# A quarter of the decay-matrix product on GpSimd, and a tanh written to PSUM, in a Mamba-2 scan

## What was changed

GpSimd multiplies the last of the four blocks of each step (head 1, second sequence), after VectorE has done the other three; TensorE waits for both before the scan. The tanh of x is written over the PSUM bank that held the projection of x, in place of a tile in SBUF, and the projection two steps later waits until that tanh has been used.

```diff
-        th = sb("th", [P, TG])
+        mat_last = sem("mat_last")
...
+            def last_matrix(n):
+                pool.wait_ge(exp_done, n + 1)
+                pool.tensor_tensor(mat[:, n % 3, 1, TRI:2 * TRI], mat[:, n % 3, 1, TRI:2 * TRI],
+                                   cbm[:, n // NCT * BG + 1, :], ALU.mult).then_inc(mat_last, 1)
+
+            last_matrix(0)
             for n in range(N):
                 if n % NCT == 1 and n > 1:
                     root(n // NCT - 1)
+                if n + 1 < N:
+                    pool.wait_ge(mat_done, HPT * (n + 2))
+                    last_matrix(n + 1)
                 if n < N - 1:
                     product(n)
...
             def tanh_x(n):
                 act.wait_ge(conv_step, (n + 1) * CONV)
-                if n >= 1:
-                    act.wait_ge(x_silu, n)
-                act.activation(th[:], xc[:, n % 2, :], ACT.Tanh).then_inc(x_tanh, 1)
+                act.activation(ps_x[n % 2][:, :], xc[:, n % 2, :], ACT.Tanh).then_inc(x_tanh, 1)
...
             def matrices(n):
-                for h in range(HPT):
-
-                    dve.tensor_tensor(mat[:, u, h, :], mat[:, u, h, :],
-                                      cbm[:, g * BG:(g + 1) * BG, :].rearrange("p b t -> p (b t)"), ALU.mult)\
-                        .then_inc(mat_done, 1)
+                dve.tensor_tensor(mat[:, u, 0, :], mat[:, u, 0, :],
+                                  cbm[:, g * BG:(g + 1) * BG, :].rearrange("p b t -> p (b t)"), ALU.mult)\
+                    .then_inc(mat_done, 1)
+                dve.tensor_tensor(mat[:, u, 1, 0:TRI], mat[:, u, 1, 0:TRI], cbm[:, g * BG, :], ALU.mult)\
+                    .then_inc(mat_done, 1)
...
-                dve.scalar_tensor_tensor(out=xs[:, n % 2, :], in0=th[:], scalar=1.0, in1=xc[:, n % 2, :],
+                dve.scalar_tensor_tensor(out=xs[:, n % 2, :], in0=ps_x[n % 2][:, :], scalar=1.0, in1=xc[:, n % 2, :],
...
             def x_proj(n):
                 if n >= 2:
-                    pe.wait_ge(conv_step, (n - 1) * CONV)
+                    pe.wait_ge(x_silu, n - 1)
...
             def scan(n):
                 pe.wait_ge(mat_done, (n + 1) * HPT)
+                pe.wait_ge(mat_last, n + 1)
```

More of the change, by code:

```diff
@@ L883, in context_keys @@
                 if p < 2:
-                    pe.wait_ge(conv_step, (N - 1 + p) * CONV)
+                    pe.wait_ge(x_silu, N - 1 + p)
                 elif p == 2:
```

## The computation

```python
proj = hidden_states @ W_in.T                     # z, xBC, dt
xBC = silu(causal depthwise conv of xBC + conv_b) # x, B, C
dt = softplus(dt + dt_bias);  A = -exp(A_log)
...
Lmat = jnp.exp(_segsum(dA))                       # decay from step s to step l, lower triangle
Y_diag = einsum('bclhn,bcshn,bhcls,bcshp->bclhp', C_c, B_c, Lmat, x_dt)
... # states carried between chunks give Y_off
y = Y_diag + Y_off + D_param * x
g = y * silu(z)
gn = g * rsqrt(mean(g * g) + EPS) * norm_w
return gn @ W_out.T
```

## Where the time went without the edit

| what | value |
|---|---|
| time, median of 3 runs | 1717.1 us (1716.67 to 1723.58) |
| profiled execution, own time | 1731.19 us |
| span of the profiled execution | 1729.4 us |
| TensorE (PE) busy | 1614.9 us, 93% |
| VectorE (DVE) busy | 1311.0 us, 76% |
| ScalarE (ACT) busy | 1222.5 us, 71% |
| GpSimd (POOL) busy | 601.3 us, 35% |
| matrices times `cbm` on VectorE, L740, 256 instructions | 232.5 us, 950 ns each |
| tanh of x on ScalarE, L680, 87 of them from 300 to 880 us | 54.8 us, 630 ns each |

### Its profile

The page is one execution under the profiler, slowest core; times in us unless marked ns, Lnnn a source line. Parts: engine busy times, 40 slices in busy tenths (PEclk is TensorE's granted clock), DMA queues, the critical chain, the costliest instruction groups (busy, mean ns, idle before and its releaser), DMA issues. The chain is left out here.

```text
span 1729.4 us, 28895 instructions
## 1 busy us (share of the span) xinstructions
PE 1614.9 (93%) x9892; PEld 1289.2 (75%) x9892; DVE 1311.0 (76%) x2048; ACT 1222.5 (71%) x2531; POOL 601.3 (35%) x469
## 2 busy tenths in 40 slices
PE   4479999999999999999999999999968999999989
PEld 3257777777777777777777677777757889999868
DVE  7859999999999999999999756765557533333345
ACT  5669999999999999999999566665524333444321
POOL 1413343434343434343433321111112563336450
PEclk9679999999999999999999999999979999999989
DMA  8956444444444444444442100000132323222221
GB/s 309 393 212 246 162 155 170 148 163 154 170 149 162 155 170 150 169 147 171 148 170 98 55 1 1 1 1 1 47 105 84 127 103 110 93 91 96 79 86 43
DMA packets 74268, 220.30 MB, mean 127 GB/s; under 512 B 8848, under 2 KB 29584, under 8 KB 72464
## 3 DMA queue, kind: packets, MB, share of 16 engines
q1 hardware_dynamic: 68464, 192.38, 31.1%
q0 software_dynamic: 5664, 26.09, 4.3%
HBM read 184.62 MB, written 33.82 MB: 126 GB/s over the span
## 5 line engine op out<-in xcount | busy, mean ns | idle before, releaser
L607 POOL TENSOR_TENSOR m_gT<-m_gy,m_zs 128x512 f32<-128x512 f32 x128 | 166.7, 1302 | 537.5 <-DVE m_gy L769 537.5
L728 DVE SCALAR_TENSOR_TENSOR m_xc<-banks,k_cw,m_xc 128x510 f32<-128x510 f32 (+2 forms) x384 | 285.4, 743 | 21.1 <-ACT m_xc L647 12.1
L868 PE MATMUL m_ps_out<-k_won,m_gT 128*128 128x256 f32 x1024 | 242.3, 379 | 3.6 <-POOL m_gT L607 2.0
L825 PE MATMUL banks<-pair_hi,m_wxz 128*128 128x512 f32 x680 | 243.8, 409 | 0.5 <-DMA m_wxz<-w_split 0.5
L740 DVE TENSOR_TENSOR m_mat<-m_mat,k_cbm 128x768 f32<-128x768 f32 x256 | 232.5, 950 | 2.0 <-ACT m_mat L668 2.0
L868 PEld LDWEIGHTS m_ps_out<-k_won,m_gT 128*128 128x128 f32 x1024 | 193.6, 189 | 36.6 <-POOL m_gT L607 3.3
L856 PE MATMUL m_ps_y<-m_mat,m_xdt 128*64 128x256 f32 (+1 forms) x2048 | 194.7, 332 | 0.0
L668 ACT ACTIVATE m_mat<-m_mat 128x1536 f32<-128x1536 f32 x128 | 188.5, 1473 | 0.1
L856 PEld LDWEIGHTS m_ps_y<-m_mat,m_xdt 128*64 128x64 f32 x2048 | 126.8, 136 | 80.0 <-issue 42.3
L659 ACT ACTIVATE m_mat<-m_a_all,k_cum 128x256 f32<-128x256 f32 x340 | 170.7, 502 | 0.0
L618 POOL TENSOR_TENSOR m_g_sum<-m_g_sum,m_g_sq 128x512 f32<-128x512 f32 x124 | 163.2, 1316 | 5.2 <-ACT m_g_sq L674 5.1
(11 more groups left out here) (305 smaller groups left out, 3695.9 us busy)
## 6 DMA issues: line engine op xcount, KB each, us to landing
m_wxz<-w_split SPq DMA_DIRECT2D x85, 512.0 KB, 3.3
m_a_all<-a_by_head SPq DMA_DIRECT2D x85, 512.0 KB, 4.3
k_w_first<-w_split SPq DMA_DIRECT2D x43, 512.0 KB, 3.4
k_a_first<-a_by_head SPq DMA_DIRECT2D x43, 512.0 KB, 4.3
w_split<-p_w_hl SPq DMA_DIRECT2D x16, 1024.0 KB, 9.9
raw<-in_w_gate_up POOLq DMA_DIRECT2D x9, 1280.0 KB, 6.8
raw<-in_w_xz SPq DMA_DIRECT2D x16, 512.0 KB, 7.9
raw<-in_w_down POOLq DMA_DIRECT2D x9, 640.0 KB, 7.9
```

The source lines that it names most:

```text
L607: pool.tensor_tensor(gT[:, n % 2, :], gy[:, n % 2, :], zs[:, n % 2, :], ALU.mult).then_inc(g_done, 1)
L728: dve.scalar_tensor_tensor(out=out[:, :, k:], in0=ps[:, :, 0:SEQ - k], scalar=cw[:, c, TAPS - 1 - k:TAPS - k], in1=out[:, :, k:], op0=ALU. ...
L825: last = pe.matmul(ps[:, :], w, a, start=m == 0, stop=m == len(terms) - 1)
L868: last = pe.matmul(ps_out[:, q * HID:(q + 1) * HID], gT[:, n % 2, q * P:(q + 1) * P], won[:, c, :], start=c == 0 and q % 2 == 0, stop=c == ...
```

## Expected

TensorE's own matmuls were taken to bound the scan step. Up to 2.4 us at the turns and perhaps 1 us at the fill, roughly offset by one more wait, left a little: 1716 us, between 1709 and 1724.

## Timing with the edit

Change in run time: -0.24%.

The changed kernel takes 1714.74 us (median of 18 runs, 1712.8 to 1720.86), the kernel before 1719.1 us (median of 18, 1716.19 to 1723.58). The ratio is 0.9976, 95% interval 0.9966 to 0.9986. That is 4.1 us less (0.0024 x 1719), between 2.4 and 5.8 us.

The account below looks back on a forecast made before the run.

Parts of the forecast that it names:

- The time forecast: Whole kernel: 1716 us, between 1709 and 1724, with chance 0.80 of staying within 0.5%.
- That TensorE limits the step: Scan stage: TensorE limits the 6.58 us step by its own matmuls, having waited 2.4 us in 580 us.
- What VectorE loses: Scan steps: one block of four goes, about 0.45 us a step, 58 us in all, none on TensorE's path.
- What GpSimd gains: Scan steps: 384 columns more, estimated 1.0 us, for some 3.6 of 6.57 us, before its next product is due.
- What comes back at the turns: Three turns between token groups in the scan: up to 2.4 us of TensorE's waits come back.
- the fill: Fill of the pipeline: perhaps 1 us comes back.
- a wait that held nothing: ScalarE's tanh of x: moving its 0.63 us output to PSUM drops a wait that cost no time.
- The idle time ahead of the tanh: ScalarE: 17.7 us over 87 steps, ended by VectorE's convolution, shrinks without freeing TensorE.
- the price of the fourth wait ahead of the scan: TensorE's queue before each scan: one more wait, set roughly equal to the gains at turns and fill.
- The sum: Whole kernel: up to 2.4 us at turns plus perhaps 1 us at the fill, against one more wait; a little left.
- the strongest way to the other side: Before each scan: the fourth wait isn't hidden, costing TensorE some 0.08 us a step, 10 us in all, ending at 1727 us.

## Looking back

### Why the prediction was right

**The main cause of the measured 4.1 us.** TensorE sets the step of the scan at 6.57 us before and after, and only places where TensorE was waiting got shorter. The change took 1.74 us from the three turns between token groups and 0.40 us from the last step, 2.1 us in all, where TensorE had waited for VectorE. Another 0.73 us came off among the first ten steps, where TensorE had waited 0.88 us for a load of weights that landed 1.1 us sooner in the trace after; no run shows that the change brought this. Together that is 2.89 us between the second and the last scan, within the interval of the times, 2.4 to 5.8 us. The rest up to 4.1 us can't be placed in a single trace.

**The time forecast was helped by luck.** 1716 us lies 1.3 us above the measured 1714.74, but it was worked out from a base of 1717.1 us, the median of three runs, and the median of 18 is 1719.1. The gain forecast was 1.1 us, and the measured one 4.1: the low base hid most of that gap. Forecast and measured change both lie well within 0.5%.

**That TensorE limits the step, though three engines looked full.** Right, and shown. The waits told it: TensorE waited 2.4 us in 580, against busy shares of 97.8% and 98.1% of the others. With two of the twelve projection matmuls left out, the step fell to 6.41 us in the kernel before and to 6.33 us with the change. So VectorE had stood 0.16 us a step under TensorE's limit already, and nothing of the 52 us taken from it could show in the usual steps: most of them turned into idle time ahead of the first instruction that uses a scan's output, 55.3 us against 8.5 before, waiting for TensorE.

**What VectorE loses.** The forecast was 0.45 us a step, a quarter of 1.82 us, 58 us in all. Measured: 0.40 us and 52 us. Half the columns don't cost half the time: 768 columns take 949 ns and 384 take 551 ns. By the Trainium skill, "VectorE: DVE Perf Modes", section "The TRN2 errata — SBUF-src ops pay a fixed extra latency per instruction", a float32 add of two tensors of N columns takes (N + 151) / 0.96 ns. Worked out for these products, that is an estimate of 957 and 557 ns; the trace agrees within 1.2%. A part cut off an instruction therefore gives back less than its share of the columns.

**What GpSimd gains.** Forecast 1.0 us for 384 columns and 3.6 us of work a step; measured 1014 ns, and 312.88 us busy in 580 us, 54%, 3.5 us a step. It was never in the way in the usual step: its block is done 5.6 us ahead of the scan that reads it.

**What comes back at the turns.** Forecast: up to 2.4 us at the turns and perhaps 1 us at the fill. Measured: 1.74 us at the turns, where 1.2 us of recorded waits are still left, and 0.40 us in the last step, which had not been named. The fill gave 0.05 us up to the second scan; the 0.73 us behind it goes with the weight load, and meets the forecast by luck as far as is known. The cause at the turns was told in part. One part is VectorE's shorter list: with the quarter moved alone the turns fell from 15.20 to 14.86 us. The other is a clash between VectorE and GpSimd that the prediction did not see: in the kernel before, the SiLU of x at a turn took 1.77 us in place of 0.68, behind a sum on GpSimd. Moving the tanh to PSUM was called a change of an output and of a wait that held nothing; in truth it takes one of the SiLU's two SBUF inputs away, and gives 0.14 us a turn by itself and 0.24 us on top of the quarter. The idle time ahead of the tanh was also read too simply: of the 17.7 us only 8.0 were laid to VectorE's convolution; after, they are 16.2 and 6.2 us.

**The step that failed: the price of the fourth wait ahead of the scan.** The sum set it roughly equal to the gains of up to 3.4 us, with about 1 us left (1717.1 to 1716 us), and the strongest way to the other side gave it 0.08 us a step, a figure for which no row stood. It costs nothing that can be seen: the usual step is 6.57 us with three waits and with four, and TensorE's weight load ahead of the scan sat idle for 42.3 us in 127 places before and for 42.5 us in as many after. Without that term the forecast's own gains come close to the 2.89 us found in the scan.

**What stays open.** Why the weights came sooner among the first ten steps. Their load is issued behind 3.8 MB of loads for the next phase. It landed 11.1 us after its issue before, 10.0 after, 11.0 with the quarter moved alone and 10.3 with the tanh moved alone; TensorE's weight load waited for it 1.12, 0, 1.01 and 0.29 us, and TensorE's steps there lost 1.14, 0.42, 1.02 and 0.59 us over the usual ones. With two projection matmuls of a step left out it landed after 10.9 us in the kernel before and 10.4 in the changed one. So the three traces with the tanh in PSUM have the shorter landings. But there is one trace of each kernel, and none shows a way from the tanh to the load, so this may be chance. ScalarE's wait for the decay rows in the same place, 1.8, 2.0, 2.1 and 1.7 us, does not follow what TensorE lost.

### What to carry to other kernels

Where several engines show 98% in a stage, read the waits of each, not the shares: the one without waits sets the pace, and taking work from another gives only what its waits at the irregular places hold, here some 3 us of 52 us moved. Then look at the next limits before you spend effort: the same change was worth 12.7 us at the last scan with TensorE 0.47 us a step lighter, and 2.9 us without, so the order of two such changes decides how either looks. When elementwise work goes to GpSimd, see which VectorE instructions run beside it with both inputs in SBUF, and move one of the inputs to PSUM if a bank is free.

### What the runs showed of the hardware

- A VectorE instruction with two SBUF inputs and a GpSimd instruction that reads SBUF held each other up, and whichever came second waited: GpSimd's product of 384 columns took 1.39 us for 1.01 behind the SiLU of x, 1380 ns in the mean of 128 with the tanh in SBUF and 1014 ns with it in PSUM; the SiLU took 1.77 us for 0.68 behind GpSimd's sum. The one that waited lost less than the records overlap: GpSimd, 0.16 us behind a SiLU of 0.68 us, lost 0.38 us. With one input in PSUM the same SiLU took 690 ns at most in all 128 cases. The Trainium skill, "SBUF — State Buffer", section "Who interferes with whom", has this as its rule: the second input of such an instruction comes through the read interface that it shares with GpSimd, and the order of issue decides who is blocked. These runs agree, with the 1.39 and the 1.77 us.
- The record of the tanh of 128 x 512 was 630 ns with its output in SBUF and 601 ns with it in PSUM, but the next ScalarE instruction started 0.53 us behind the tanh in both.
- The length of a ScalarE record is not its cost. In the changed kernel with two projection matmuls of a step left out, where ScalarE sets the pace, the Relus that make the decay differences read 0.67 us, and 0.50 us in the kernel before:

```profile
499.93 0.67 ACT L668 ACTIVATE m_mat<-k_a_first,k_cum 128x256 f32<-128x256 f32 x1
500.33 0.56 ACT L670 ACTIVATE m_mat<-k_a_first,k_cum 128x128 f32<-128x128 f32 x1
...
500.62 0.67 ACT L668 ACTIVATE m_mat<-k_a_first,k_cum 128x256 f32<-128x256 f32 x1
```

```profile
608.92 0.50 ACT L659 ACTIVATE m_mat<-m_a_all,k_cum 128x256 f32<-128x256 f32 x1
...
609.32 0.39 ACT L661 ACTIVATE m_mat<-m_a_all,k_cum 128x128 f32<-128x128 f32 x1
...
609.61 0.50 ACT L659 ACTIVATE m_mat<-m_a_all,k_cum 128x256 f32<-128x256 f32 x1
```

In both, a pair starts every 0.69 us: neighbours overlap in the records, here more so in the kernel where ScalarE had no gap, and only the distance of the starts tells what one costs.
